# Layer-norm statistics in one place, a deeper weight prefetch, earlier down loads and a merged silu in an attention and feed-forward layer

### What does this kernel compute?

```python
xn = _layernorm(x)                      # x: 32 x 2048 x 1024
q = _l2norm(proj(Wq)); k = _l2norm(proj(Wk)); v = proj(Wv)   # 16 heads of 64
attn = softmax(q k^T + bias)            # window of 128 keys ahead, ALiBi
s = (attn v) Wo^T
h = silu(xn wg^T) * (xn wu^T)           # 3072 wide, int weights / 127
g = silu(h wd^T)
return x + s * g
```

### Which lines change?

The statistics of a tile (sum and sum of squares for each of four blocks of 128 tokens, then small GpSimd operations, a square root and a reciprocal) were issued in two halves: two blocks after the q transposes, the other two and the rest after the v projection. They are now issued together after the q transposes. Gate and up weights are requested three units ahead instead of two. The first two loads of down weights are issued ahead of attention, except in the first tile. The epilogue's silu covers 1024 columns in one instruction instead of 512 in each of two.

```diff
-        def ln_stats_tc(gt, tc):
-            ... Copy with accum_out, Square with accum_out
-        def ln_stats_fin(gt):
+        def ln_stats(gt):
+            for tc in range(TCN):
+                ... Copy with accum_out, Square with accum_out
             P.op("gp", lambda e: e.tensor_scalar_mul(
...
-            if hc + 2 < HCN:
-                pf.append(load_gu_hc("wg", hc + 2, f"wg{g}_{hc + 2}"))
-                pf.append(load_gu_hc("wu", hc + 2, f"wu{g}_{hc + 2}"))
+            if hc + 3 < HCN:
+                pf.append(load_gu_hc("wg", hc + 3, f"wg{g}_{hc + 3}"))
+                pf.append(load_gu_hc("wu", hc + 3, f"wu{g}_{hc + 3}"))
...
-            for hh in range(2):
-                P.op("act", (lambda e, pt=pt, off=off, hh=hh: e.activation(
-                    GBUF[:, 512 * hh:512 * hh + 512],
-                    pt[:, off + 512 * hh:off + 512 * hh + 512],
-                    AF.Silu, scale=CST[:, 2:3])), ...
+            P.op("act", (lambda e, pt=pt, off=off: e.activation(
+                GBUF[:, :], pt[:, off:off + 1024], AF.Silu, scale=CST[:, 2:3])),
+                reads=[bp[2 * (tc % 2)], bp[2 * (tc % 2) + 1], bCST], ...
...
-                for hc in range(2):          # loads at the start of a tile
+                for hc in range(3):
...
             if has_ln:
-                ln_stats_tc(g + 2, 0)
-                ln_stats_tc(g + 2, 1)
+                ln_stats(g + 2)
             # k and v projections of the next tile
...
-            if has_ln:
-                ln_stats_tc(g + 2, 2)
-                ln_stats_tc(g + 2, 3)
-                ln_stats_fin(g + 2)
             nwq0 = load_wa("wq", 0, f"wq0_{g + 1}") if g + 1 < n_iters else None
             wo_s = load_wa("wo", 0, f"wo0_{g}"), load_wa("wo", 1, f"wo1_{g}")
+            wd_slots = ([load_wd2(0, f"wd{g}_0"), load_wd2(1, f"wd{g}_1")]
+                        if prep_q is None else None)
             for qb in range(TCN):
                 attn_qb(g, qb, wo_s, filler)
...
-            wd_slots = [load_wd2(0, f"wd{g}_0"), load_wd2(1, f"wd{g}_1")]
+            if wd_slots is None:
+                wd_slots = [load_wd2(0, f"wd{g}_0"), load_wd2(1, f"wd{g}_1")]
```

More of the change, by code:

```diff
@@ L375, in load_xe @@
                 src).then_inc(sem, 16)), writes=bXE4, tag=tag)
-        def ln_stats_tc(gt, tc):
[L378 to L386, removed]
-        def ln_stats_fin(gt):
+        def ln_stats(gt):
+            for tc in range(TCN):
+                xsl = XL[:, 1024 * tc:1024 * (tc + 1)]
+                P.op("act", (lambda e, xsl=xsl, tc=tc: e.activation(
+                    GBUF[:, :], xsl, AF.Copy,
+                    accum_out=st(LNS4 + tc))),
+                    reads=[bXL], writes=[bG, bLN1], tag=f"lnsum{gt}_{tc}")
+                P.op("act", (lambda e, xsl=xsl, tc=tc: e.activation(
+                    GBUF[:, :], xsl, AF.Square,
+                    accum_out=st(LNSS4 + tc))),
+                    reads=[bXL], writes=[bG, bLN1], tag=f"lnss{gt}_{tc}")
             P.op("gp", lambda e: e.tensor_scalar_mul(
@@ L578, in epilogue_tc @@
             bp = bpsA if tc < 2 else bpsB
-            for hh in range(2):
-                P.op("act", (lambda e, pt=pt, off=off, hh=hh: e.activation(
-                    GBUF[:, 512 * hh:512 * hh + 512],
-                    pt[:, off + 512 * hh:off + 512 * hh + 512],
-                    AF.Silu, scale=CST[:, 2:3])),
-                    reads=[bp[2 * (tc % 2) + hh], bCST],
-                    writes=[bG], tag=f"gsilu{g}_{tc}_{hh}")
+            P.op("act", (lambda e, pt=pt, off=off: e.activation(
+                GBUF[:, :], pt[:, off:off + 1024], AF.Silu, scale=CST[:, 2:3])),
+                reads=[bp[2 * (tc % 2)], bp[2 * (tc % 2) + 1], bCST],
+                writes=[bG], tag=f"gsilu{g}_{tc}")
             P.op("dve", (lambda e, tc=tc: e.tensor_tensor(
@@ L796, in tile @@
                     prep_q.pop(0)()
-                for hc in range(2):
+                for hc in range(3):
                     pf.append(load_gu_hc("wg", hc, f"wg{g}_{hc}"))
@@ L846, in build_nc @@
         load_x(0, "ldx0")
-        for _tc in range(TCN):
-            ln_stats_tc(0, _tc)
-        ln_stats_fin(0)
+        ln_stats(0)
         ln_apply(0)
@@ L852, in build_nc @@
         load_x(1, "ldx1")
-        for _tc in range(TCN):
-            ln_stats_tc(1, _tc)
-        ln_stats_fin(1)
+        ln_stats(1)
         ln_apply(1)
```

### What does the profiler show before the change?

The page is one execution under the profiler, slowest core; times in us unless marked ns, Lnnn a source line. Parts: engine busy times, 40 slices in busy tenths (PEclk is TensorE's granted clock), DMA queues, the critical chain, the costliest instruction groups (busy, mean ns, idle before and its releaser), DMA issues.

```text
span 4409.3 us, 60069 instructions; the slowest of 8 cores (4388.7 to 4409.3 us)
## 1 busy us (share of the span) xinstructions
PE 3500.6 (79%) x20160; PEld 1673.8 (38%) x20160; DVE 1223.3 (28%) x2246; ACT 1985.3 (45%) x2952; POOL 131.3 (3%) x292
## 2 busy tenths in 40 slices
PE   2523577888888888888888888888888888888987
PEld 1312333443434343443434343443434343444443
DVE  0101111324232232324232232324232323324141
ACT  4323421635545363635545363635546362635352
POOL 1100000000000000000000000000000000000000
PEclk6666689999999999999999999999999999999999
DMA  5666634434343434334343434334343434334342
GB/s 137 147 155 138 129 112 145 137 122 166 108 167 99 162 118 155 132 120 170 109 164 106 156 117 153 132 123 166 113 167 110 146 118 166 124 108 165 108 147 93
DMA packets 276421, 596.40 MB, mean 135 GB/s; under 512 B 71072, under 2 KB 71072, under 8 KB 258720
## 3 DMA queue, kind: packets, MB, share of 16 engines
q1 hardware_dynamic: 236192, 464.63, 32.7%
q0 software_dynamic: 39936, 127.94, 10.3%
HBM read 558.92 MB, written 60.82 MB: 141 GB/s over the span
## 4 chain that ended last, share of the span: by engine, by line
PE 51%; DMA 14%; ACT 14%; issue 10%; DVE 9%; POOL 0%; SPq 0%; DVEq 0%; ACTq 0%; POOLq 0%
PE psB L521 10%; PE psB L538 9%; PE psA L564 7%; PE psB L564 7%; PE psA L498 7%; PE psA L693 5%; DVE STAT L456 3%; PE psA L613 3%; DMA WA<-wdT_s 3%; DMA WGU<-wgT_s 2%; ACT GBUF L580 2%; DMA WGU<-wuT_s 2%; DVE GBUF L586 2%; ACT GBUF L379 2%; ACT AOF L684 1%
## 5 line engine op out<-in xcount | busy, mean ns | idle before, releaser
L498 PE MATMUL psA<-WA,XN 128*128 128x512 bf16 x3072 | 725.3, 394 | 223.6 <-DVE TM L466 87.3
L538 PE MATMUL psB<-XN,WGU 128*128 128x512 bf16 x3072 | 742.1, 385 | 52.5 <-ACT GBUF L580 35.0
L521 PE MATMUL psB<-XN,WGU 128*128 128x512 bf16 x3072 | 751.8, 389 | 26.1 <-DMA WGU<-wgT_s 16.8
L498 PEld LDWEIGHTS psA<-WA,XN 128*128 128x128 bf16 x3072 | 302.0, 101 | 640.6 <-issue 325.6
L546 DVE TENSOR_TENSOR HID<-psB,TSC 128x512 bf16<-128x512 f32 x384 | 262.7, 690 | 837.0 <-PE psB L538 375.3
L538 PEld LDWEIGHTS psB<-XN,WGU 128*128 128x128 bf16 x3072 | 302.3, 99 | 433.8 <-issue 87.4
L521 PEld LDWEIGHTS psB<-XN,WGU 128*128 128x128 bf16 x3072 | 288.6, 99 | 375.9 <-issue 69.6
L580 ACT ACTIVATE GBUF<-psA,CST 128x512 f32<-128x512 f32 x64 | 44.0, 687 | 812.2 <-PE psB L564 763.8
L529 ACT ACTIVATE TSC<-psB,CST 128x512 bf16<-128x512 f32 x384 | 259.3, 686 | 274.9 <-PE psB L521 252.1
L631 DVE TENSOR_TENSOR PT<-PT,EB 128x512 bf16<-128x512 bf16 x496 | 211.0, 425 | 540.6 <-ACT PT L626 517.3
L586 DVE TENSOR_TENSOR GBUF<-GBUF,SBS 128x1024 f32<-128x1024 f32 x64 | 78.4, 1225 | 912.7 <-ACT GBUF L580 912.7
(11 more groups left out here) (88 smaller groups left out, 2833.6 us busy)
## 6 DMA issues: line engine op xcount, KB each, us to landing
WGU<-wgT_s SPq DMA_DIRECT2D x384, 256.0 KB, 2.7
WGU<-wuT_s SPq DMA_DIRECT2D x384, 256.0 KB, 2.7
WD<-wdT_s SPq DMA_DIRECT2D x96, 512.0 KB, 4.6
WA<-wdT_s SPq DMA_DIRECT2D x96, 512.0 KB, 3.8
XL<-x POOLq DMA_DIRECT2D x16, 2048.0 KB, 10.8
WA<-wkT_s SPq DMA_DIRECT2D x32, 1024.0 KB, 7.1
WA<-wvT_s SPq DMA_DIRECT2D x32, 1024.0 KB, 7.0
XE<-x POOLq DMA_DIRECT2D x16, 2048.0 KB, 9.5
```

The costliest lines, as they stand in the source:

```text
L498: last = e.matmul(psA[:, 512 * tc:512 * tc + 512], XN[p1][:, 512 * dc + 128 * tc:512 * dc + 128 * tc + 128], wap[:, 512 * dc:512 * dc + 51 ...
L521: last = e.matmul(psB[:, go:go + 512], gap[:, goff + 128 * dc:goff + 128 * dc + 128], XN[p][:, 512 * dc:512 * dc + 512], start=(dc == 0), ...
L538: last = e.matmul(psB[:, uo:uo + 512], uap[:, uoff + 128 * dc:uoff + 128 * dc + 128], XN[p][:, 512 * dc:512 * dc + 512], start=(dc == 0), ...
```

### How fast was the old version?

| | |
|---|---|
| time, median of 3 runs | 4425.5 us (4414.6 to 4837.12) |
| the profiled execution's own time | 4410.88 us |
| its span on the slowest core | 4409.3 us |
| TensorE busy (matmul) | 3500.6 us, 79% |
| ScalarE busy | 1985.3 us, 45% |
| VectorE busy | 1223.3 us, 28% |
| GpSimd busy | 131.3 us, 3% |
| ScalarE table loads | 175 of 1283 ns |
| DMA queue of SyncE | 464.63 MB, 32.7% of 16 engines |

### What did the forecast say?

A chain alternating between TensorE and in-order ScalarE was taken to bound a steady tile. Terms -117 + 98 - 22 + about 5 made 36 us less than 4425.5; predicted 4388 us, 4340 to 4435 in 8 of 10 cases.

### Faster or slower?

The kernel now needs 1.3% less time.

The changed kernel takes 4353.92 us (median of 9 runs), the kernel before 4416.04 us over the runs made beside it; executions in which the cores of a die ran at a lower granted clock are left out of all ratios and of the times of the experiments. The ratio is 0.9866, 95% interval 0.9849 to 0.9883: 59 us less, between 52 and 67. The profiled execution has a span of 4346.9 us on its slowest core, after 4409.3 us.

A forecast was written before the change was run, and what follows sets the result against it.

The forecast's parts named there:

- The trade: Statistics leave the start of attention, about 117 us gained, and stand ahead of the k normalisation, 98 us lost.
- the net of the trade: Start of attention against k normalisation: 117 us gained, 98 us lost, 19 us net.
- the count of tiles in the loss: Ahead of the k normalisation: 7.0 us a tile, 98 us lost, charged to 14 tiles.
- The slow matmuls behind a stall: Start of attention: about 2.3 us a tile regained; behind the new stall, second k half: slowness should mostly hide.
- The silu: Epilogue, ahead of the q normalisation: merged silu about 1.1 us against 1.47 a pair; 1.4 us a tile, 22 us gained.
- The loads: k and v weights leave a unit later, costing nothing or up to 1 us a tile; early down loads remove no wait.

### Why was the prediction right in kind and too small?

**The main cause.** The kernel became 59 us faster by two of its four edits. With the layer-norm statistics put back in two halves, the second of them ahead of attention, it is 36 us slower again (plus or minus 11); with the epilogue's silu split again, 31 us slower (plus or minus 13); with the loads as before, 3 us (plus or minus 13), which is nothing. The three add up to 70 us, which agrees with 59 within their errors. Both edits shorten chains of ScalarE work for which TensorE waits: the move of the statistics saves 8.91 us a tile at the start of attention and costs 7.52 ahead of the k normalisation, and saves 10 us or more in the first tile; the merged silu saves 1.7 us a tile ahead of the q normalisation.

**The trade was foreseen.** The prediction said that the wait of 6.32 us at the start of attention, with 2.3 us of slow matmuls behind it, would go, and that the same ScalarE work would then stand ahead of the k normalisation, where nothing hides it. The traces show this: the wait for the exponentials fell from 85.0 to 8.5 us in all, the wait of the projections for the normalisation rose from 87.3 to 152.2 us. The changed kernel without the statistics takes 4229.69 us, and its stretch from the q to the k transposes falls from 40.81 to 31.23 us, so that work is the whole stall.

**The term that was mis-sized: the net of the trade.** The prediction set 117 us gained at the start of attention against 98 us lost ahead of the k normalisation, 19 us net; putting the halves back measured 36, and the interval (25 to 47) excludes 19. In an ordinary tile both prices were near: the gain was put at 8.4 us and is 8.91, the loss at 7.0 and is 7.52, so the net of 1.4 us a tile is as forecast. The step that failed is the count of tiles in the loss: it was charged to 14 tiles, the first among them. The first tile pays nothing and gains more than the others: the second tile starts 10 us earlier (727.5 after 737.8 us), 6.6 of it from the first tile's attention, and with the halves back 16 us later again (743.8). With the net of the 13 other tiles this makes 18 + 10 = 28 us between the kernels before and after, and 24 + 16 = 40 against the kernel with the halves back; the measured 36 lies between.

**Why the first tile pays nothing.** There gate and up weights are still being prepared, and ahead of the k projection TensorE waits for k weights and not for ScalarE. With the statistics together the k weights come sooner. From the first tile's q transposes to its first k matmul it takes 27.4 us in the changed kernel, and as long (27.5 to 27.6) in the three other kernels that issue the first tile's statistics together; it takes 34.5 in the kernel before and 37.2 with the halves back (medians of the cores). Core 0, kernel before (q transposes, request of the k weights, first k matmuls):

```profile
328.62 3.55 PE L479 MATMUL psA<-IDT,TM 128*128 128x128 bf16 x32
...
357.67 1.21 SPq L235 DMA_DIRECT2D WA<-wkT_s  x2
...
363.94 9.81 PE L498 MATMUL psA<-WA,XN 128*128 128x512 bf16 x32 [30.43 <-DMA WA<-wkT_s]
```

and kernel after, with the first of the statistics' GpSimd operations:

```profile
325.84 2.05 PE L478 MATMUL psA<-IDT,TM 128*128 128x128 bf16 x32
...
345.22 0.22 POOL L388 TENSOR_SCALAR STAT<-STAT 128x4 f32<-128x4 f32 x1 [28.28 <-ACT GBUF L384]
...
345.58 1.20 SPq L235 DMA_DIRECT2D WA<-wkT_s  x2
...
352.72 9.04 PE L497 MATMUL psA<-WA,XN 128*128 128x512 bf16 x32 [23.49 <-DMA WA<-wkT_s]
```

GpSimd also issues the loads of this preparation, in program order. In the changed kernel it waits there for ScalarE's statistics: from 12 us ahead of the q transposes to the request of the k weights it issues 1 load, where it issued 9. In the 20 us from the q transposes on, the DMA engines are busy 0.48 of the time instead of 0.81, and SyncE requests the k weights 20.1 us after the q transposes instead of 28.3 (medians). That the missing loads let the stores ahead of this request end sooner is the likely link; no run isolates it. Part of it is lost again, as the v projection starts 35.7 us after the k transposes instead of 31.9.

**Two small terms.** The v stretch and the later attention each became 0.25 us a tile shorter, 6 us together, and stood in no term. The experiments place them in part. The v stretch is 28.44 us with the halves back, 27.94 in the changed kernel and 27.51 with the loads as before: the move shortens it by 0.5 us and the later requests lengthen it by 0.4. The later attention is 76.44 before, 76.37 with the loads as before and 76.2 in every kernel with the new loads, which so gain about 0.2 us there. Why the move shortens the v stretch isn't shown.

**Why the trade isn't even.** Without any statistics the k stretch takes 31.23 and the first attention stretch 16.13 us. The statistics therefore cost 2.1 us (33.29 less 31.23) and 8.9 us (25.04 less 16.13), 11.0 a tile, before, and 9.6 (40.81 less 31.23) after. One table load less explains most of the 1.4 us: the layer norm's square root now stands beside those of k, and ScalarE's list of groups has 45 table loads for the roots of q and k where it had 58, 13 fewer, each of 1283 ns. In the kernel before:

```profile
L460 ACT ACT_TABLE_LOAD x58 | 74.4, 1283 | 83.1 <-DVE STAT L456 83.1
```

and in the kernel after:

```profile
L459 ACT ACT_TABLE_LOAD x45 | 57.7, 1283 | 72.2 <-DVE STAT L455 72.2
```

The Trainium skill (ScalarE: Activation LUTs, "Table sets: the hidden batching unit") has the rule "Batch activation calls by **set**, not by function"; this trace agrees, with 13 loads.

**The slow matmuls behind a stall.** The prediction counted them at attention as lost (2.3 us) and behind the new stall as hidden. Windows of TensorE behind the old stall (kernel before; columns: from and to, length, busy us and instructions, granted clock as a share of full, DMA share, GB/s):

```profile
2091.00:2097.00 6.00, 5.57 (x26) 0.55 0.27 90
2097.00:2103.00 6.00, 6.00 (x60) 1.00 0.42 116
```

and behind the new one (kernel after):

```profile
2011.00:2017.00 6.00, 5.67 (x16) 0.59 0.00 0
2017.00:2023.00 6.00, 6.00 (x29) 1.00 0.02 4
```

In the 6 us after either wait (6.32 and 7.39 us without a matmul) the mean granted clock is 0.55 and 0.59, near the lower of its two levels (1.2 of 2.4 GHz); in the next 6 us, after matmuls nearly without a gap, it is full. Behind the new stall the 32 matmuls of the second k half take 9.29 us, where 32 without a gap at full clock take 7.07. Yet from the start of that half to the v projection the timeline of an ordinary tile has 22.7 us before (2036.51 to 2059.22) and 22.9 after (2011.33 to 2034.27): before, the same half waited for the k normalisation in four pieces. So this step held. The first row of the v projection in the kernel before:

```profile
2059.22 7.07 PE L498 MATMUL psA<-WA,XN 128*128 128x512 bf16 x32
```

That the array runs at half its clock after idling and at full clock again after sustained work is what the Trainium skill (TensorE: Matmul & The Clock Gate, "What's actually happening") states; the windows agree.

**The silu.** Predicted: about 1.1 us for a merged one, 1.4 us a tile, 22 us. Measured: 1.11 us, and 1.7 us less in the q stretch, although the first bank is released 0.4 us later (TensorE's first wait in a tile is 1.36 us where it was 0.93). With the silu split again the kernel is 31 us slower, plus or minus 13; the 22 us lie inside, so this term stands. The Trainium skill (ScalarE: Activation LUTs, "What ACT_TABLE_LOAD costs") gives 186 ns + 0.833 ns a column and 93 ns for a pointer operand, an estimate of 1132 ns for this instruction; the trace has 1113.

**The loads.** Predicted: a loss of about 5 us, since k and v weights are requested a unit later. From the second tile on, each core of the changed kernel waits 3.1 to 6.8 us in all for these weights, 4.9 on average; in the kernel before and with the loads as before none waits for them. The tile before the last, which has no statistics, is 3.1 us longer although its silus are shorter (TensorE waits 3.4 us there for v weights on the slowest core); with the loads as before it is 228.0 us again, against 231.7. The sign and about the size were right, and in the time (3 us plus or minus 13) it is too small to be seen.

**Sum.** The trade was put at -19 and measured -36 plus or minus 11, the silu at -22 and measured -31 plus or minus 13, the loads at +5 and can't be told from nothing. The forecast was 4388 us, 37 less than the 4425.5 it started from and only 28 less than the 4416 measured beside the changed kernel. Measured were 4354 us: inside the range, but 59 us less by the ratio, so the gain was forecast too small.

### What carries over to other kernels?

When work on an in-order engine is moved from one place to another, price it at both places, and count for each how many iterations pay it: the first tile here had the gain and not the loss. Put a function that needs its own activation table beside others that use the same table; the load that falls away is here 1.28 of the 1.4 us a tile by which the gain exceeds the loss. Look at the first iteration apart: other work runs beside it, and a change of one engine's order can move transfers that the engine issues. A later request for weights may hide behind a stall: without the statistics, TensorE waits for v weights in 11 places instead of 4, though no run shows that the request is the cause.

### What was not expected of the hardware?

A switch of activation tables takes no more than its load here: the square root at 2087.47 us of the kernel before ends after 0.20 us, the next load follows at 2087.69, and the exponential at 2088.98, 1.3 us from end to start. The Trainium skill (ScalarE: Activation LUTs, "What ACT_TABLE_LOAD costs") adds a drain of about 1.38 us to each switch, 2.66 us together; by this trace it isn't there.

```profile
2087.47 0.20 ACT L404 ACTIVATE STAT<-STAT 128x4 f32<-128x4 f32 x1
2087.69 1.28 ACT L622 ACT_TABLE_LOAD   x1
2088.98 0.20 ACT L622 ACTIVATE STAT<-CST 128x1 f32<-128x1 f32 x1
```

These rows of ScalarE's timeline stand at the start of attention. One result stays open: in the first tile TensorE waits 27.5 us for v weights in the kernel before and 30.6 to 33.6 in the five others (medians of the cores), also where the statistics are in two halves again.
